# Flamingo block, two gated cross-attention layers: first queries and keys spread into the rings by matmuls, GpSimd taking the keys' low halves and the mask sum, dense matmuls between

## The edit

The way to the first max tile of layer 0 and the loop over the first 60 tiles are rebuilt:

- Head 0 no longer goes through DRAM. A new function `repeat` multiplies the split keys (and queries) in SBUF by small selection matrices of zeros and ones, which puts the 8 channels on the rows where the ring wants them, in bank 6; ScalarE copies the bank into the ring (`copy_over`), with the row of ones as its bias. Other heads still come from DRAM.
- Only the first three key chunks are projected ahead of the loop; later ones are projected, split and repeated inside it, three and two chunks ahead. ScalarE evacuates each projected chunk twice (rounded, and in full), and GpSimd subtracts for the low half (`low_keys`), in place of VectorE.
- GpSimd's filling of the whole key ring with ones ahead of the loop goes; only the second head's slot is set, in two parts, later.
- The mask is no longer read ahead of the loop and summed by ScalarE: its eleven pieces are loaded during the heads of layer 0, and GpSimd adds them as 32-bit words, then folds them.
- On the SyncE queue the context is loaded right after x, and the weights of the later stages after the first keys.
- Matmuls into banks that nobody reads (`warm`) stand ahead of all else (16), in the gaps of the queries' chain, and six ahead of each `repeat` in the loop.
- The maxima are turned into rows by fp32r matmuls with an identity instead of fp32 transposes. The output bias rows of layer 1 are loaded later.

```diff
--- before.py
+++ after.py
...
+REPEATS = [0, "q"] + list(range(1, KCH))
+REPEAT_AT = {u: n for n, u in enumerate(REPEATS)}
+RING_SET = KRING + 2
+MASK_LEFT = 160
...
-        k_st = [of[:, 0:KST * PARTS * HALF].bitcast(F32R).rearrange("p (a b w) -> p a b w", a=KST, b=PARTS)
-                for of in (flat3(probs)[:, 2 * TQ:], spare)]
+        sum_stage = [spare[:, n * MCH * TQ // 4:(n + 1) * MCH * TQ // 4] for n in range(2)]
+        k_st = [of[:, 0:KST * PARTS * HALF].rearrange("p (a b w) -> p a b w", a=KST, b=PARTS)
+                for of in (k_ring[:, KW + HALF * UPPER:], spare.bitcast(F32R))]
+        mask_sum = spare[:, KST * PARTS * HALF:KST * PARTS * HALF + MCH * TQ // 4]
+        k_sum = spare[:, TQ:2 * TQ].rearrange("p (a w) -> p a w", a=2)
+        r_at = KW + 2 * PARTS * HALF
+        r_k = k_ring[0:HD, r_at:r_at + PARTS * P].rearrange("p (n r) -> p n r", n=PARTS)
+        r_q = k_ring[0:HD, r_at + PARTS * P:r_at + 3 * PARTS * P].rearrange("p (n r) -> p n r", n=2 * PARTS)
...
             def load_first0():
-                sp.wait_ge(sem("ring_set"), RING_SET)
-                first_queries(0)
-                store_k(0)
+                store_q(0)
+                for g, (c0, c1) in enumerate(K_GROUPS):
+                    store_k(0, c0, c1)
+                    if g == 0:
+                        sp.wait_ge(sem("ring_set"), RING_SET)
+                        sp.wait_ge(sem("q_stored0"), 16 * 2)
+                        load_queries(0, 1)
+                        sp.wait_ge(sem("copied_over"), REPEAT_AT["q"] + 1)
+                        keys_stored(0, c1)
+                        load_keys(0, 1, g)
                 keys_stored(0)
-                for g in range(len(K_GROUPS)):
-                    load_keys(0, 0, g)
-                sp.wait_ge(sem("q_stored0"), 16 * 2)
-                load_queries(0, 1)
-                for g in range(len(K_GROUPS)):
+                sp.wait_ge(sem("copied_over"), NCH + 1)
+                for g in range(1, len(K_GROUPS)):
                     load_keys(0, 1, g)
                 load_queries(0, 2)
...
                         load_keys(l, h, g)
+                    if l == 0 and h - KRING <= NFULL // MCH:
+                        check_mask(h - KRING)
             sp.dma_start(x_sb[:, :, :], a["x"].rearrange("(t p) c -> p t c", p=P)).then_inc(sem("x_in"), 16)
+            load_context()
+            load_first0()
             setup()
-            load_first0()
-            check_mask()
             load_heads(0)
...
+            def selections():
+                link(nc.gpsimd.memset(r_k[:, :, :].bitcast(F32), 0.0))
+                link(nc.gpsimd.memset(r_q[:, :, :].bitcast(F32), 0.0))
+                one = ident_f[0:HD, 0:HD].rearrange("p (b d) -> p b d", b=1).broadcast_to([HD, PARTS, HD])
+                for part in range(PARTS):
+                    for half in range(2):
+                        row = HB * half
+                        of_k = r_k[:, part, row + part * PARTS * HD:row + (part + 1) * PARTS * HD].rearrange("p (b d) -> p b d", b=PARTS)
+                        nc.gpsimd.tensor_scalar(of_k, one, 1.0, 0.0, ALU.mult, ALU.add).then_inc(sem("selected"), 1)
+                        pool.wait_ge(sem("selected"), 2 * (part * 2 + half) + 1)
+                        of_q = r_q[:, half * PARTS + part, row:row + KR].rearrange("p (b x) -> p b x", b=PARTS)[:, :, part * HD:part * HD + HD]
+                        nc.gpsimd.tensor_scalar(of_q, one, 1.0, 0.0, ALU.mult, ALU.add).then_inc(sem("selected"), 1)
...
+                selections()
+                pool.wait_ge(sem("xn_q0"), QT)
                 set_ring()
...
+            def low_keys(c):
+                w = chunk_w[c]
+                pool.wait_ge(sem("k_evac0"), 2 * c + 2)
+                nc.gpsimd.tensor_tensor(k_st[0][:, c % KST, 1, 0:w], k_sum[:, c % 2, 0:w], k_st[0][:, c % KST, 0, 0:w].bitcast(F32),
+                                        ALU.subtract).then_inc(sem("k_split0"), 1)
+                pool.wait_ge(sem("k_split0"), c + 1)
+            def put_mask_together():
+                words = mask_sum.bitcast(I32)
+                link(nc.gpsimd.memset(mask_sum, 0.0))
+                for c in range(NFULL // MCH + 1):
+                    pool.wait_ge(sem(f"mask_in{c % 2}"), 16 * (c // 2 + 1))
+                    rows, n = (P, MCH * TQ // 4) if c < NFULL // MCH else (TAIL, TQ // 4)
+                    new = sum_stage[c % 2].bitcast(I32)[0:rows, 0:n]
+                    if c:
+                        pool.wait_ge(sem("mask_met"), c)
+                    nc.gpsimd.tensor_tensor(words[0:rows, 0:n], words[0:rows, 0:n], new, ALU.add).then_inc(sem("mask_met"), 1)
+                pool.wait_ge(sem("mask_met"), NFULL // MCH + 1)
+                n = MCH * TQ // 8
+                while n > MASK_LEFT:
+                    link(nc.gpsimd.tensor_tensor(words[:, 0:n], words[:, 0:n], words[:, n:2 * n], ALU.add))
+                    n //= 2
+                nc.gpsimd.tensor_tensor(words[:, 0:n], words[:, 0:n], words[:, n:2 * n], ALU.add).then_inc(sem("mask_folded"), 1)
...
             constants()
+            for c in range(NCH):
+                low_keys(c)
+                if c == 2:
+                    more_constants()
+                if c == UPPER:
+                    pool.wait_ge(sem("copied_over"), REPEAT_AT["q"] + 1)
+                    pool.wait_ge(sem("q_stored0"), 16 * 2)
+                    set_ones(0, HALF * UPPER, 0)
+            pool.wait_ge(sem("copied_over"), NCH + 1)
+            for n in range(KST):
+                pool.wait_ge(sem(f"k_stored0_{n}"), 16 * len(range(n, NCH, KST)))
+            set_ones(HALF * UPPER, TK, 2)
+            put_mask_together()
...
-            def project_k():
-                for c in range(NCH):
-                    w = chunk_w[c]
-                    act.wait_ge(sem("k_proj0"), c + 1)
-                    if c >= KST:
-                        act.wait_ge(sem(f"k_stored0_{c % KST}"), 16 * (c // KST))
-                    A(k_st[0][:, c % KST, 0, 0:w], ps[:, c % 2, 0:w], ACT.Identity, bias=b_col[:, 0, 1:2]).then_inc(sem("k_evac0"), 1)
+            def project_k(c):
+                w = chunk_w[c]
+                act.wait_ge(sem("k_proj0"), c + 1)
+                if c >= KST:
+                    act.wait_ge(sem(f"k_stored0_{c % KST}"), 16 * (c // KST))
+                    act.wait_ge(sem("repeated"), REPEAT_AT[c - KST] + 1)
+                A(k_st[0][:, c % KST, 0, 0:w], ps[:, 4 + c % 2, 0:w], ACT.Identity, bias=b_col[:, 0, 1:2]).then_inc(sem("k_evac0"), 1)
+                if c >= 2:
+                    act.wait_ge(sem("k_split0"), c - 1)
+                A(k_sum[:, c % 2, 0:w], ps[:, 4 + c % 2, 0:w], ACT.Identity, bias=b_col[:, 0, 1:2]).then_inc(sem("k_evac0"), 1)
+            def copy_over(what):
+                act.wait_ge(sem("repeated"), REPEAT_AT[what] + 1)
+                if what == "q":
+                    act.wait_ge(sem("ring_set"), RING_SET)
+                    A(q_ring[:, 0:HALF], ps[:, 6, :], ACT.Identity).then_inc(sem("copied_over"), 1)
+                else:
+                    act.wait_ge(sem("selected"), 4 * PARTS + 2)
+                    A(k_ring[:, HALF * what:HALF * what + chunk_w[what]], ps[:, 6, 0:chunk_w[what]], ACT.Identity,
+                      bias=one_rows[:, 0:1]).then_inc(sem("copied_over"), 1)
...
-            def sum_mask(c):
-                act.wait_ge(sem(f"mask_in{c % 2}"), 16 * (c // 2 + 1))
-                rows, n = (P, MCH * TQ // 2) if c < NFULL // MCH else (TAIL, TQ // 2)
-                if c:
-                    act.wait_ge(sem("mask_summed"), c)
-                A(mask_junk[0:rows, 0:n], mask_stage[c % 2][0:rows, 0:2 * n].bitcast(U16), ACT.Copy,
-                  accum_out=m_sum[0:rows, c:c + 1]).then_inc(sem("mask_summed"), 1)
...
+            turned("q0", Q_BANK[0], x_t)
+            act.wait_ge(*weight_in(0, "k"))
+            project_k(0)
+            act.wait_ge(*weight_in(0, "q"))
+            project_q(0)
+            project_k(1)
+            copy_over(0)
+            copy_over("q")
+            project_k(2)
+            copy_over(1)
+            for c in range(NCH):
+                if c + 3 < NCH:
+                    project_k(c + 3)
+                if c + 2 < NCH:
+                    copy_over(c + 2)
+                set_v(c)
             act.wait_ge(sem("g_in"), 32)
             A(g_tanh[:, :], g_raw[:, :], ACT.Tanh).then_inc(sem("g_tanh"), 1)
-            act.wait_ge(sem("att_w_in0"), ATT_IN)
-            project_q(0)
-            project_k()
-            for c in range(NCH):
-                set_v(c)
-                if c < NFULL // MCH + 1:
-                    sum_mask(c)
-            act.wait_ge(sem("mask_summed"), NFULL // MCH + 1)
             exp_all(0)
...
-            def split_keys():
-                for c in range(NCH):
-                    dve.wait_ge(sem("k_evac0"), c + 1)
```

(160 more changed lines are left out.)

84 lines of the change are left out of this document (44 added, 40 removed).

## What the kernel has to compute

```python
x = x + tanh(g_xattn[0]) * xattn0(layernorm(x), ctx, ctx, ...)      # no mask
x = x + tanh(g_ffn[0])   * moe_ffn0(x, ...)                         # layer norm, top-2 gate, gelu
x = x + tanh(g_xattn[1]) * xattn1(ctx, ctx, layernorm(x), mask, ...)
x = x + tanh(g_ffn[1])   * moe_ffn1(x, ...)                         # top-2 router, silu(a) * g
# xattn: q = x @ Wq.T + bq; k, v from ctx likewise; per head of 8 channels
#        softmax(q k^T * scale [masked]) v, then @ Wo.T + bo
```

## Where the time went without the edit

| | |
|---|---|
| time, median of 3 | 2675.84 us (2675.59 to 2676.3) |
| profiled execution | 2680.53 us, span 2678.5 us |
| PE busy | 2498.9 us (93%) |
| VectorE (DVE) busy | 2157.2 us (81%) |
| ScalarE (ACT) busy | 1935.9 us (72%) |
| GpSimd (POOL) busy | 27.6 us (1%) |
| mean granted TensorE clock | 0.949 of full speed |
| chain that ended last | PE 63%, DVE 32%, the SyncE queue 2%, DMA 1% |

### Profiler output for the unedited kernel

The page is one execution under the profiler, slowest core; times in us unless marked ns, Lnnn a source line. Parts: engine busy times, 40 slices in busy tenths (PEclk is TensorE's granted clock), DMA queues, the critical chain, the costliest instruction groups (busy, mean ns, idle before and its releaser), DMA issues.

```text
span 2678.5 us, 50842 instructions
## 1 busy us (share of the span) xinstructions
PE 2498.9 (93%) x21050; PEld 959.8 (36%) x21052; DVE 2157.2 (81%) x2215; ACT 1935.9 (72%) x3545; POOL 27.6 (1%) x27
## 2 busy tenths in 40 slices
PE   3379999999999999999796899999999999999989
PEld 1243333333333333334342333333333333333343
DVE  5469999999999999953436899999999999999144
ACT  2058888888888888885331388888888888888932
POOL 4000000000000000000000000000000000000000
PEclk9559999999999999999796799999999999999989
DMA  7120000000000000003100000000000000000000
GB/s 250 69 82 21 29 29 29 29 29 29 28 28 28 29 29 29 22 25 117 54 1 22 4 30 28 28 28 28 28 28 30 29 29 29 28 28 14 1 0 8
DMA packets 36417, 94.36 MB, mean 35 GB/s; under 512 B 4020, under 2 KB 14808, under 8 KB 35928
## 3 DMA queue, kind: packets, MB, share of 16 engines
q1 hardware_dynamic: 34744, 90.69, 9.3%
q10 hardware_dynamic: 1440, 0.40, 0.1%
HBM read 75.08 MB, written 15.74 MB: 34 GB/s over the span
## 4 chain that ended last, share of the span: by engine, by line
PE 63%; DVE 32%; SPq 2%; DMA 1%; issue 1%; ACT 1%; DVEq 0%; ACTq 0%
DVE m_part L657 29%; PE ps L978 22%; PE ps L930 19%; PE ps L949 9%; PE ps L1079 4%; PE ps L1087 3%; SPq L299 1%; PE ps L890 1%; PE ps L920 1%; DMA probs<-in_mask_t 1%; PE ps L882 1%; DVE probs L613 1%; SPq L308 1%; PE ps L992 1%; PE ps L1099 1%
## 5 line engine op out<-in xcount | busy, mean ns | idle before, releaser
L657 DVE TENSOR_REDUCE m_part<-ps 128x2 f32<-128x1024 f32 (+1 forms) x1664 | 1933.1, 1184 | 168.2 <-PE ps L949 164.0
L495 ACT ACTIVATE probs<-ps 128x512 f32<-128x512 f32 (+1 forms) x3264 | 1760.0, 595 | 313.8 <-PE ps L930 197.8
L978 PE MATMUL ps<-probs,v_all 128*9 128x256 f32 x13056 | 1010.8, 382 | 1.6 <-ACT o_raw L475 0.5
L930 PE MATMUL ps<-q_ring,k_ring 35*128 35x512 f32 x3264 | 872.1, 497 | 0.6 <-ACT q_ring L484 0.4
L949 PE MATMUL ps<-k_ring,q_ring 33*128 33x512 f32 (+1 forms) x3328 | 732.2, 419 | 63.2 <-DVE m_part L657 34.6
L930 PEld LDWEIGHTS ps<-q_ring,k_ring 35*128 35x128 f32 x3264 | 348.5, 183 | 709.1 <-ACT probs L495 612.3
L949 PEld LDWEIGHTS ps<-k_ring,q_ring 33*128 33x128 f32 x3328 | 350.0, 194 | 150.7 <-DVE m_part L657 107.1
L978 PEld LDWEIGHTS ps<-probs,v_all 128*9 128x9 f32 x13056 | 195.3, 89 | 549.2 <-ACT probs L495 465.3
L794 DVE TENSOR_TENSOR probs<-probs,ps 128x512 f32<-128x512 f32 x64 | 39.7, 682 | 77.6 <-ACT probs L528 70.1
L528 ACT ACTIVATE probs<-ps,b_col 128x512 f32<-128x512 f32 x64 | 44.0, 687 | 72.3 <-PE ps L1079 72.2
L678 DVE RECIPROCAL r_den<-ps 128x8 f32<-128x8 f32 x32 | 6.6, 207 | 107.0 <-PE ps L957 106.7
(11 more groups left out here) (127 smaller groups left out, 590.3 us busy)
## 6 DMA issues: line engine op xcount, KB each, us to landing
k_ring<-k_parts SPq DMA_DIRECT2D x384, 96.0 KB
k_ring<-k_parts SPq DMA_DIRECT2D x128, 112.2 KB
probs<-in_mask_t SPq DMA_DIRECT2D x10, 640.0 KB, 4.5
k_parts<-probs SPq DMA_DIRECT2D x12, 512.0 KB, 3.1
k_parts<-big SPq DMA_DIRECT2D x12, 512.0 KB, 3.1
q_ring<-q_parts SPq DMA_DIRECT2D x120, 32.0 KB
big<-in_w SPq DMA_DIRECT2D x1, 2048.0 KB, 10.5
q_parts<-probs SPq DMA_DIRECT2D x4, 512.0 KB, 3.5
```

The costliest lines, as they stand in the source:

```text
L495: A(probs[0:k, n % PSLOTS, HALF * half:HALF * half + HALF], ps[0:k, e_bank(unit), :], ACT.Exp, scale=SCALE).then_inc(sem(f"exp_done{l}"), 1)
L657: V.tensor_reduce(m_part[:, h % 2, :, p, c], mx(n % 2)[:, :, 0:chunk_w[c]], AX.X, ALU.max).then_inc(sem(f"mx_done{l}"), 1)
L930: pe.matmul(bank, k_ring[row:row + ROWS_EXP, koff:koff + P], q_ring[row:row + ROWS_EXP, qoff:qoff + HALF], start=not masked, stop=True).th ...
L978: mm = pe.matmul(ps[32 * g:32 * g + VW, 7, 0:QGW], v_all[:, t, h, :], probs[:, n % PSLOTS, QGW * g:QGW * g + QGW], start=(t == 0), stop=(t ...
```

## A guess before measuring

No engine was full in the first 198 us; a chain of layer norm, keys' DRAM round trip and mask load bound it. 25 + 13 x 6.3 + 15 gives 122 us, 76 us off: 2598 us predicted, 2572 to 2640.

## Timing with the edit

Faster: a run takes 2.8% less time than it did.

The changed kernel took 2597.93 us (median of 4, 2590.09 to 2626.93) against 2675.72 us before: a ratio of 0.9722, 95% interval 0.9653 to 0.9791, or 77.8 us less. Executed again beside other runs it took 2598.36 us against 2678.96, a ratio of 0.9696 (0.9669 to 0.9723).

The account below looks back on a forecast made before the run.

Parts of the forecast that it names:

- The main cause: Layer 0's first 198 us: the main loop starts earlier, first stage 122 us against 198, 76 us off the end.
- The first maximum: Start of the first loop in layer 0: first maximum estimated at 25 us, no terms given.
- The pace of the loop: First loop of layer 0: 6.3 us a chunk of four tiles, 13 chunks, with a full-clock loop's handshakes.
- the eight tiles of the next head: After the 13 chunks: head 1's eight tiles add 15 us, giving 122 us in all.
- The chunk at the low clock: First loop, TensorE at the low clock: 9.8 us a chunk, at the full clock about half.
- Six dense matmuls: Within a loop chunk on TensorE at the low clock: dense matmuls priced at 6 x 0.42 us.
- GpSimd held up the layer norm: Start of layer 0: GpSimd memsets beside the layer norm, which ends at 28.4 us, leave the path; not priced alone.
- GpSimd's work cost the maxima nothing: Heads after the first loop: GpSimd's mask sum hides under the heads, no time added.
- the strongest way to a slower kernel: GpSimd's subtraction in series, 12.5 us a chunk, and mask sum stalling VectorE, 15 us more: 2692 us; slower 0.03.
- the loop stay at the low clock: First loop of layer 0 at 9.8 us a chunk throughout: 167 us, the kernel about 2645 us.
- The fp32r rows: Turning maxima into rows by fp32r matmuls: perhaps 2 us gained.

## Looking back

### Why the prediction was right

The prediction named 2598 us and the kernel took 2597.93, but partly by luck: the stage gained more than was forecast, and not all of that reached the median; the profiled execution gave back 31 us in a later stage, and the other three of its set lie 12 us apart, with no profile to say where.

- **The main cause was named.** The kernel is faster because its main loop starts earlier: the last maximum of the first loop came at 113.11 us in the profiled execution and at 109.97 in another, against 197.79 before. That is 85 to 88 us where 76 were forecast.
- **It breaks into three parts, none of which was priced alone.** With the mask's load and sum left out, the old kernel took 33 us less, and its last first-loop maximum came 33.1 us sooner. The first maximum came 48.3 us sooner (74.6 to 26.3 us): the layer norm ended at 10.5 instead of 28.4 us (17.9 us), and the way from there to the first maximum took 15.8 instead of 46.2 us (30.4 us), now without the DRAM round trip and with three key chunks projected ahead instead of thirteen. No run takes these back one by one, so the 30.4 us are read from the traces. The loop from the first to the last maximum became 6.4 us shorter than the old one without the mask (90.1 to 83.7), though it now holds the key projection. The sum is 87.8 us.
- **The first maximum, put at 25 us without terms, came at 26.3.** Of this 2.8 us are a new wait: the first tile lay in its bank at 23.42 us, and VectorE waited until 26.22 for small constants that GpSimd makes behind the third chunk's subtraction. The layer norm no longer lies on the way: the chain of waits begins with the load of the query weights, which lands at 13.39 us, after the layer norm's end.
- **The pace of the loop was taken too slow.** The forecast was 25 us to the first maximum, 82 for 13 chunks of 6.3 us, and 15 for the eight tiles of the next head, 122 us in all; the profiled execution measured 26.3, 73.5 and 13.4, together 113.1. So the term that was off is the chunk, 5.65 us on average: it took 8.3 us at a granted clock of 0.50 and 4.82 at 1.00. What was guessed wrong is the mix of the two: the loop ran at 1.00 from about 48 to 86 us, up to 75 us at the pace of TensorE, with VectorE's four maxima just under it (4.63 of 4.82 us).
- **The chunk at the low clock, worked out as 9.8 us and measured as 8.3, was near by errors that cancel in part.** Six dense matmuls were priced at 2.5 us, but the loop holds one, of 0.54 us; against that the keys took 2.00 us where 1.46 was forecast and the repeat 1.15 where 0.8 was, the tiles 2.6 where 3 was, and the values 2.0 as forecast. With six at 0.54 us each the chunk would have taken some 11 us, by estimate.
- **The dense matmuls carry part of this.** The same kernel without the 35 of the start and the loop ran its loop at granted clocks of 0.50 to 0.74 and took 9.5 us more; from the first to the last maximum it took 95.1 us instead of 83.7, so that without them the loop would have lost 5.0 us on the old one without the mask instead of gaining 6.4. On "TensorE: Matmul & The Clock Gate", the Trainium skill says under "What's actually happening" that the clock is held at half unless recent activity releases it; here the trace agrees in that more matmuls went with a higher clock, 1.00 for some 36 us of the loop with them and a mean of 0.50 to 0.74 without, but the engine's records were full or nearly so in both.
- **GpSimd held up the layer norm, as was said.** With 20.9 us of memsets put back beside it, an instruction of 8 elements a partition took 5.03 us instead of 0.17 and ended with the first memset, the first maximum came 16.6 us later, and the kernel took 12 us more. The Trainium skill, on "SBUF — State Buffer" under "Who interferes with whom", says that VectorE's tensor_scalar can contend for a port pair with GpSimd, in which case the later one blocks until the other is done: the trace agrees. But the memsets alone were no 17 us of the old kernel: moved behind the layer norm there, they left the time unchanged (ratio 0.9997), since the first copies of queries then waited for the rings, until 36.59 us.
- **GpSimd's work cost the maxima nothing, as forecast.** Its eleven additions of the mask took 30.0 us in all, and the maxima kept their mean:

```profile
L774 DVE TENSOR_REDUCE m_part<-ps 128x2 f32<-128x1024 f32 (+1 forms) x1664 | 1933.6, 1183 | 128.2 <-PE ps L1101 114.5
...
L503 POOL TENSOR_TENSOR big<-big 128x1280 int32<-128x1280 int32 (+1 forms) x11 | 30.0, 2726 | 724.3 <-DMA big<-in_mask_t 724.3
```

  The mean is 1183 ns against 1184 before, and the longest single maximum took 1229 ns in both, so that none was lengthened. The same section of the Trainium skill says that a tensor_reduce never contends with GpSimd on this chip; the trace agrees. GpSimd's subtraction, 1.27 us a chunk, stands in the chain of waits only ahead of the first maximum. So the strongest way to a slower kernel, the subtraction in series and the mask sum stalling VectorE, did not come about; nor did the loop stay at the low clock, for which the forecast had the last maximum at 167 us.
- **The fp32r rows show no gain where 2 us were forecast:** one such matmul takes 276 ns in the median, the fp32 transpose took 273. No run puts the transposes back alone.
- **What was missed:** TensorE's clock in the last head of layer 1. In the profiled execution it fell to 0.50 for about 90 us, after the last head's maxima were done, and cost 30 us. Of the nine executions of the changed kernel on record one lay that high. It is no fixed cost of the change: another execution of the same program kept 1.00 there, and two of 13 executions of the kernel before took 2707.5 and 2707.7 us, 31 us over their median, as did one of ten of the old kernel with its memsets moved (2709.8 us); no profile shows that these are the same fall. What starts it stays open; more matmuls in that stage were tried, and no execution as slow came with them, or in the four without.

### What to carry to other kernels

When the loop behind a start-up is full, the start-up is worth what its last wait ends sooner, so price it by the time at which the loop can begin, not by the work removed: moving work from one wait of the way into the next, as the memsets alone, changes nothing. A second engine's memset, though nobody waits for it, can hold a short instruction of the first until it ends; look for a tiny instruction with a huge time. Where TensorE is full at the low clock, unread matmuls can pay for themselves, but measure by taking them away. Count in the trace what a helper issues: here one argument was taken for a count of six and was the number of a bank.

### What the runs showed of the hardware

An instruction of VectorE (tensor_scalar) on 128 x 8 elements took 8.95 us beside a GpSimd memset of 10.97 us, 5.03 us beside one of 6.93, and 0.17 us without. TensorE's granted clock fell to 0.50 and stayed there for about 90 us in a stage where its records were 100% busy, in one execution, and stayed at 1.00 in another of the same program, with its records 100% busy there too; in 20 us ScalarE then did 23 instructions (12.2 us busy) where it did 37 at 1.00 (18.6 us busy), 30 us in all. A dense matmul (128 x 512, bf16) took 0.54 us of the chain at a granted clock of 0.50 and 0.32 at 1.00.
